# An AdaLN attention and mixture-of-experts kernel: the order around its two batch boundaries, the place of its routed blocks and of the routed tiles' last pass

### What is the reference?

```python
h = _layernorm(x) * (1 + ca) + sa
q, k, v = elu(h @ Wq.T) + 1, elu(h @ Wk.T) + 1, h @ Wv.T
kv = einsum('bhtd,bhte->bhde', k, v)
z = 1.0 / (einsum('bhtd,bhd->bht', q, k.sum(axis=2)) + 1e-06)
x = x + ga * (einsum('bhtd,bhde,bht->bhte', q, kv, z) @ Wo.T)
h = _layernorm(x) * (1 + cb) + sb
logits = (h / max(norm(h), 1e-12)) @ router_w
rw, selected = top_k(softmax(logits), 2);  rw = rw / sum(rw)
out = sum over e of combine[:, e, None] * (h @ Wa[e] @ Wb[e])
x = x + gb * out
```

### What was edited?

VectorE divides the first q of each batch by its denominator before it does other work of the boundary: for tile 0 ahead of the next norm, M's low part, phi of k and a gate; for tile 8 ahead of phi of the last q. The sum of k of the second batch is asked for behind the v projection of the last tile. Step 7 is written out, and its normalisation, routing and table places come later among the first dense tiles. The block table moves from before the tile 8 expert products to step 10; blocks 0 to 22 move to steps 10 to 13, with seven in each of 11 to 13. Each q of the dense stage is transposed in the step ahead of its own, not two ahead. The additions of six first-batch tiles (`finish`) move into steps 14 and 15, with their loads from `parts` behind step 13; those of two remain ahead of the last tile's halves, none behind them.

```diff
@@ -356,10 +356,11 @@
         TABLE = 11
         LOGITS = 2 * P
         TOP2 = 10
-        SLOTS = {9: ((), (), (), (0,)), 10: ((1,), (2, 3), (4,), (5,)), 11: ((6,), (7, 8), (9,), (10,)),
-                 12: ((11,), (12, 13), (14,), (15,)), 13: ((16,), (17, 18), (19,), (20,)), 14: ((21,), (22,), (), ())}
+        SLOTS = {10: ((), (), (), (0, 1)), 11: ((2,), (3, 4), (5, 6), (7, 8)), 12: ((9,), (10, 11), (12, 13), (14, 15)),
+                 13: ((16,), (17, 18), (19, 20), (21, 22))}
         NO_SLOTS = ((), (), (), ())
         LAST_STEP = max(SLOTS)
+        FINISH = {14: ((), (0, 1)), 15: ((2,), (3, 4, 5))}
...
@@ -456,31 +457,30 @@
             sp.wait_ge(attn_mm, TG)
             sp.dma_start(wa_f[:], chunked(wa)).then_inc(wa_in, 16)
             reload_x(TB + 1)
+            reload_x(TB + 2)
+            reload_x(TB + 3)
             for s in range(MBLK - 1):
                 load_meta(s)
-            reload_x(TB + 2)
-            reload_x(TB + 3)
-            for i in range(TB + 1, NT):
+            for i in range(TB + 2, NT):
                 for s in sum(SLOTS.get(i, NO_SLOTS), ()):
                     if s + MBLK - 1 < BLOCKS:
                         load_meta(s + MBLK - 1)
-                if i + 3 < NT:
-                    reload_x(i + 3)
-                if i >= TB + 3:
-                    store(i - 3)
-            in_all(sp, blk_out, BLOCKS)
-            for n in range(TG):
-                load_parts(n)
-            store(NT - 3)
+                if i + 2 < NT:
+                    reload_x(i + 2)
+                store(i - 2)
+                if i == LAST_STEP + 1:
+                    in_all(sp, blk_out, BLOCKS)
+                    for n in range(TG):
+                        load_parts(n)
+            for n in range(TG - 2):
+                store_routed(n)
             store(NT - 2)
-            for n in range(TG // 2):
+            for n in range(TG - 2, TG):
                 store_routed(n)
             for g in range(2):
                 sp.wait_ge(last_out_ready, g + 1)
                 half = cols(g, C // 2)
                 sp.dma_start(out_t[:, NT - 1, half], xq[:, NT - 1, half]).then_inc(out_done, 16)
-            for n in range(TG // 2, TG):
...
+                if i == TG + 2:
+                    for s in range(3):
+                        gather_block(s)
...
-            for i in range(TG):
+            for i in range(TG - 1):
                 step(i)
+            inverse_std_2(TG - 1)
             inverse_std(dense(TG))
+            inverse_norm(TG - 1)
+            inverse_std(dense(TG + 1))
+            inverse_norm(TG)
+            scatter_rows(TG - 2)
+            inverse_norm(TG + 1)
             scatter_rows(TG - 1)
-            inverse_norm(TG)
-            inverse_std(dense(TG + 1))
-            inverse_norm(TG + 1)
-            for s in range(3):
-                gather_block(s)
             inverse_std(dense(TG + 2))
             inverse_norm(TG + 2)
             add_ffn(TG)
-            for s in SLOTS[TG + 1][3]:
-                block_slot(s)
             for i in range(TG + 2, NT):
...
+                copy_v(t)
+                if t == NT - 1:
+                    sum_k_out(1)
                 square_rows(i)
...
                 a, b, c, d = SLOTS.get(i, NO_SLOTS)
                 copy_logits_T(i)
+                if i + 1 < NT:
+                    split_qz(i + 1)
                 exp_gap(i)
                 for s in a:
                     block_slot(s)
-                if i + 2 < NT:
-                    split_qz(i + 2)
...
             mask_kv(0)
-            next_norm(TB + 1, 1)
-            rest_of_m(0)
-            phi_k(TB)
-            floor_gate_row(3)
...
+            def count_rows():
+
+                dve.wait_ge(total_mm, 1)
+                nc.vector.tensor_tensor(ex_count[:], total_ps, base_row[:], ALU.subtract).then_inc(table_step, 1)
+
             def make_tables():
 
                 first = 0
                 blocks = (P, BLOCKS, E)
-                dve.wait_ge(total_mm, 1)
-                nc.vector.tensor_tensor(ex_count[:], total_ps, base_row[:], ALU.subtract).then_inc(table_step, 1)
                 dve.wait_ge(table_step, first + 1)
...
             def step(i):
                 t = i + TB + 1
-                if t <= NT:
-                    phi_q(t - 1)
+                phi_q(t - 1)
                 if t + 1 < NT:
                     statistics(t + 1, xq[:, t + 1, :])
-                if i + 1 == TB:
-                    mask_kv(1)
-                    dve.wait_ge(ksum_ready, B)
                 normalise_q(i + 1)
                 if i >= 1:
                     choose(i - 1)
-                if t < NT:
-                    phi_k(t)
+                phi_k(t)
                 if t + 1 < NT:
                     modulate(t + 1, xq[:, t + 1, :], mods[:, CA, 1, :], mods[:, SA, 1, :])
                 add_attention(i)
                 statistics_2(i)
                 rest_of_qz(i + 1)
                 modulate_2(i)
-                if i >= 1 and i < TB - 1:
+                if i >= 1:
                     end_rows(i - 1)
                     find_slots(i - 1)
                 if t == NT - 2:
                     gate_wo(1)
-                if i == TB - 1:
-                    rest_of_m(1)
-                    end_rows(i - 1)
-                    find_slots(i - 1)
                 if t + 1 < NT:
                     rest_of_hT(t + 1)
 
             def dense_step(i):
                 a, b, c, d = SLOTS.get(i, NO_SLOTS)
+                if i + 1 < NT:
+                    rest_of_qz(i + 1)
+                if i == TG + 2:
+                    make_tables()
+                for n in FINISH.get(i, NO_SLOTS)[0]:
+                    finish(n)
                 top2(i)
                 scale_up(i)
                 for s in a:
                     block_slot(s)
                 if i + 1 < NT:
                     add_attention(i + 1)
-                    between = [lambda: rest_of_qz(i + 2)] if i + 2 < NT else []
-                    norm_2(i + 1, between + [lambda s=s: block_slot(s) for s in b])
+                    norm_2(i + 1, [lambda s=s: block_slot(s) for s in b])
+                for n in FINISH.get(i, NO_SLOTS)[1]:
+                    finish(n)
                 for s in c:
                     block_slot(s)
                 gate_ffn(i - 1)
@@ -1391,51 +1389,64 @@
                     rest_of_hT(dense(i + 1))
                 if i == LAST_STEP:
                     gate_y(BLOCKS - 1)
-                if i + 3 < NT:
-                    normalise_q(i + 3)
+                if i + 2 < NT:
+                    normalise_q(i + 2)
                 rest_of_s(i)
 
             dve.wait_ge(ksum_ready, 1)
             dve.wait_ge(wo_gated, 1)
             normalise_q(0)
+            next_norm(TB + 1, 1)
+            rest_of_m(0)
+            phi_k(TB)
             rest_of_hT(TB + 1)
             rest_of_qz(0)
+            floor_gate_row(3)
             dve.wait_ge(route_consts, ROUTE_CONSTS)
-            for i in range(TG):
+            for i in range(TG - 1):
                 step(i)
 
+            mask_kv(1)
+            dve.wait_ge(ksum_ready, B)
+            normalise_q(TG)
+            choose(TG - 2)
+            add_attention(TG - 1)
+            statistics_2(TG - 1)
+            rest_of_qz(TG)
+            rest_of_m(1)
             normalise_q(TG + 1)
             add_attention(TG)
-            norm_2(TG, (lambda: rest_of_qz(TG + 1), lambda: choose(TG - 1)))
+            statistics(dense(TG), xq[:, TG, :])
+            rest_of_qz(TG + 1)
+            modulate(dense(TG), xq[:, TG, :], mods[:, CB, 1, :], mods[:, SB, 1, :])
+            modulate_2(TG - 1)
+            rest_of_hT(dense(TG))
+            phi_q(NT - 1)
+            end_rows(TG - 2)
+            find_slots(TG - 2)
+            add_attention(TG + 1)
+            norm_2(TG + 1, (lambda: choose(TG - 1),))
             end_rows(TG - 1)
-            find_slots(TG - 1)
-            rest_of_hT(dense(TG))
-            make_tables()
-            add_attention(TG + 1)
-            norm_2(TG + 1)
             top2(TG)
             scale_up(TG)
             rest_of_hT(dense(TG + 1))
+            find_slots(TG - 1)
             normalise_q(TG + 2)
             rest_of_s(TG)
-            rest_of_wb(0)
             top2(TG + 1)
             rest_of_qz(TG + 2)
+            scale_up(TG + 1)
+            add_attention(TG + 2)
+            norm_2(TG + 2, (lambda: rest_of_wb(0),))
             rest_of_wb(1)
+            rest_of_hT(dense(TG + 2))
+            count_rows()
+            gate_ffn(TG)
             normalise_q(TG + 3)
-            add_attention(TG + 2)
-            norm_2(TG + 2)
-            rest_of_qz(TG + 3)
-            scale_up(TG + 1)
-            gate_ffn(TG)
-            for s in SLOTS[TG + 1][3]:
-                block_slot(s)
-            rest_of_hT(dense(TG + 2))
-            normalise_q(TG + 4)
             rest_of_s(TG + 1)
             for i in range(TG + 2, NT):
```

(132 more changed lines are left out.)

### Where does the old version spend its time?

The page is one execution under the profiler, slowest core; times in us unless marked ns, Lnnn a source line. Parts: engine busy times, 40 slices in busy tenths (PEclk is TensorE's granted clock), DMA queues, the critical chain, the costliest instruction groups (busy, mean ns, idle before and its releaser), DMA issues.

```text
span 465.0 us, 6890 instructions
## 1 busy us (share of the span) xinstructions
PE 414.2 (89%) x2131; PEld 332.4 (71%) x2131; DVE 341.2 (73%) x738; ACT 161.1 (35%) x338; POOL 182.7 (39%) x225
## 2 busy tenths in 40 slices
PE   5999998997799999999597769799999999999891
PEld 2677777875678888887375557688788887878681
DVE  7777888878398999999379588675764748546457
ACT  1745554333123333332123322324344243441200
POOL 0134445234153674467153340406447173532210
PEclk9999999999799999999799788999999999999997
DMA  8999000000301211120239112122423335220294
GB/s 282 388 387 385 6 0 0 1 0 1 125 25 45 27 43 43 28 36 34 25 133 296 25 33 60 24 68 96 134 65 118 92 99 157 93 108 1 70 360 182
DMA packets 26225, 47.60 MB, mean 102 GB/s; under 512 B 6541, under 2 KB 6925, under 8 KB 26192
## 3 DMA queue, kind: packets, MB, share of 16 engines
q1 hardware_dynamic: 20848, 34.82, 23.5%
q0 software_dynamic: 4192, 10.26, 7.1%
q10 hardware_dynamic: 1152, 2.10, 1.2%
HBM read 36.51 MB, written 12.50 MB: 105 GB/s over the span
## 4 chain that ended last, share of the span: by engine, by line
PE 45%; DVE 29%; issue 11%; ACT 7%; POOL 7%; DMA 1%; ACTq 0%; POOLq 0%; DVEq 0%; SPq 0%
PE bank L1496 12%; PE bank L1662 5%; PE bank L1704 3%; PE bank L1705 3%; PE bank L1733 2%; PE bank L1724 2%; PE bank L1739 2%; PE bank L1734 2%; DVE bn L999 2%; PE bank L1653 2%; POOL var_eps L523 2%; PE bank L1768 2%; DVE h L1018 2%; DVE den L1133 1%; ACT hT_hi L705 1%
## 5 line engine op out<-in xcount | busy, mean ns | idle before, releaser
L1496 PE MATMUL bank<-w_hi,hT_hi 128*128 128x512 f32 x192 | 57.2, 420 | 0.0
L1496 PE MATMUL bank<-w_hi,hT_lo 128*128 128x512 f32 x192 | 52.4, 395 | 0.4 <-DVE hT_lo L1023 0.4
L1496 PE MATMUL bank<-w_lo,hT_hi 128*128 128x512 f32 x192 | 52.6, 396 | 0.1
L523 POOL TENSOR_SCALAR var_eps<-mean_var 128x1 f32<-128x1 f32 x24 | 14.1, 588 | 84.5 <-DVE mean_var L1002 84.0
L621 POOL DMA_INDIRECT parts<-y_blk,meta_blk x23 | 23.4, 1019 | 58.8 <-DVE y_blk L1252 53.4
L1496 PEld LDWEIGHTS bank<-w_hi,hT_lo 128*128 128x128 f32 x192 | 36.5, 191 | 9.0 <-DVE hT_lo L1023 1.1
L1496 PEld LDWEIGHTS bank<-w_lo,hT_hi 128*128 128x128 f32 x192 | 36.5, 191 | 8.8 <-DVE w_lo L1027 0.5
L1496 PEld LDWEIGHTS bank<-w_hi,hT_hi 128*128 128x128 f32 x192 | 34.0, 192 | 6.5 <-issue 1.4
L544 POOL TENSOR_TENSOR k_acc<-k_acc,k_sb 128x512 f32<-128x512 f32 x14 | 24.2, 1731 | 24.4 <-DVE k_sb L1053 24.4
L1018 DVE SCALAR_TENSOR_TENSOR h<-h,rstd,mods 128x512 f32<-128x512 f32 x24 | 24.5, 1022 | 9.8 <-POOL rstd L525 9.4
L705 ACT ACTIVATE hT_hi<-bank 128x256 fp32r<-128x256 f32 x48 | 15.6, 375 | 43.8 <-PE bank L1496 34.2
(11 more groups left out here) (225 smaller groups left out, 1020.9 us busy)
## 6 DMA issues: line engine op xcount, KB each, us to landing
xq<-x SPq DMA_DIRECT2D x18, 256.0 KB, 3.8
wmod_raw<-wmod SPq DMA_DIRECT2D x4, 1024.0 KB, 15.1
part<-parts SPq DMA_DIRECT2D x16, 256.0 KB, 5.1
out<-xq SPq DMA_DIRECT2D x15, 256.0 KB, 2.7
wmod_raw<-wmod SPq DMA_DIRECT2D x4, 512.0 KB, 5.4
wo_f<-wo SPq DMA_DIRECT2D x2, 1024.0 KB, 10.8
wa_raw<-wa SPq DMA_DIRECT2D x1, 2048.0 KB, 17.3
xq<-x SPq DMA_DIRECT2D x1, 2048.0 KB, 19.9
```

The source lines that it names most:

```text
L523: nc.gpsimd.tensor_scalar(var_eps[:], mean_var[:, 1:2], LN_EPS, None, ALU.add).then_inc(var_ready, 1)
L1496: last = mm(dst, part[:, cols(k)], w_of(k), start=(part is hi and w_of is w_hi_of and k == 0), stop=(part is passes[2][0] and w_of is pass ...
```

### How long did it take before?

| | us |
|---|---|
| median of three runs | 467.03 |
| the profiled execution | 467.25 |
| span of its record | 465.0 |
| TensorE matmul busy | 414.2 (89%) |
| VectorE busy | 341.2 (73%) |
| GpSimd busy | 182.7 (39%) |
| ScalarE busy | 161.1 (35%) |

### Did it help?

The edit saved 4.2% of the run time.

The changed kernel takes 448.0 us (median of four runs, 445.72 to 448.48) against 467.32 us beside it: 0.9582 of before, 95% interval 0.9527 to 0.9637. Forecast were 450 us, 441 to 461. The profiled execution took 448.48 us, with a span of 446.7 us.

The account below looks back on a forecast made before the run. TensorE was taken to set the pace in the dense steps, so only waits and the end could shrink: 5.3 + 4.5 + 3 + 6 - 2, about 17 us off 467.03, gives 450 us, range 441 to 461.

Parts of the forecast that it names:

- The end: Behind TensorE's last product: the half tile's addition becomes the last, without eight more behind it; 5.3 us less, same last store.
- The sum of k: Asked for behind the v projection: a delay of 5 to 6 us covers TensorE's 5.2 us wait; 4.5 us saved.
- The first q: Start of the second stage: dividing it ahead of gate and next norm takes some 3 of TensorE's 5.3 us wait.
- The caution that M, the product of kv and Wo, must still be ready: Start of the second stage: M must still be ready, so not all of the 5.3 us wait goes.
- The stretch up to step 10 and the dense steps: Routing and block table leave the first dense tiles' way, 6 us back; later table and seven-block steps cost 2 us.
- the prediction's warning: Seven-block steps: GpSimd's gathers and scatters might hold each for 5 us, part of 20 us ending the kernel near 469 us.
- its other warning: Step 10 might wait 5 us for its table and first block, part of 20 us ending the kernel near 469 us.

### Why was the prediction right, and which terms of it were not?

**The main cause.** Three waits left the path that sets the end: VectorE's first division by the denominator at the start of the second stage, the sum of k of the second batch, and the additions behind the last half tile. With all three put back in the changed kernel it took 465.75 us, 0.9978 of the kernel before (interval 0.9954 to 1.0002), where the whole change had given 448.0 us and 0.9582. So about 18.5 us hang on these three, and everything else, the later block table, the seven blocks a step and the later routing, gives nothing measurable in sum by itself.

**The end: 5.3 us forecast.** The step was that the last half tile's addition would be the last one. It is: TensorE's last transpose of s to the end took 17.20 us before and takes 10.38, 6.8 us less. With the additions alone put back that stretch took 17.17 us again and the kernel 452.06 us, 4.9 us worse by the ratios. The forecast took off the additions behind the half tile, which was right in mechanism; it left out that the half tile itself had stood behind those of four other tiles. It now waits for TensorE alone, and its addition ends 8.27 us after that transpose began instead of 9.45.

**The sum of k: 4.5 us forecast.** The step was that asking for it behind the v projection delays it by more work than TensorE's wait for it. Right in mechanism, too small. The delay was 6.7 us; the wait of 5.16 us went, and with it the slow products behind it, 5.04 us at a granted clock of 0.53, which cost some 2.4 us more. The stretch is 7.3 us shorter, and with the sum put back alone the kernel took 454.86 us, 7.1 us worse by the ratios. The granted clock in that stretch was 0.85 before and 1.00 after. The Trainium skill, page "TensorE: Matmul & The Clock Gate", section "What's actually happening", says that the gate gives TensorE 1.2 or 2.4 GHz by how busy it has been; the trace agrees: the sum and the four products behind it took 3.58 us behind the wait, at a granted clock of 0.50, and 1.79 us without it, at 1.00.

**The first q: 3 us forecast.** The step was that VectorE divides it ahead of the next norm and a gate, which takes 3 of the 5.3 us that TensorE waited for it. The stretch became 4.9 us shorter; with the old order put back alone the kernel took 451.11 us, 3.2 us worse by the ratios, with overlapping intervals. The caution that M, the product of kv and Wo, must still be ready was needless: TensorE now waits 0.22 us for M's low part. What held the gain below the 5.3 us of the wait was a new one of 2.15 us for the second q; with the old order put back it was gone.

**The stretch up to step 10 and the dense steps: 6 us saved, 2 us lost, forecast.** This is where the sum was wrong. The steps were that routing and the block table leave the way to the first dense tiles, and that the dense steps lose a little to the later table and to GpSimd, which has little room with seven blocks a step. From the attention of tile 7 to step 10 the kernel became 9.8 us faster, of which some 2 are the first block's work and a transpose of q, moved into the dense steps. Waits of 3.3 us for the experts' counts, 2.0 for the first block and 2.0 of 3.3 for s went, and one of 3.6 us for h of tile 8 came. In steps 10 to 15 it became 10.4 us slower: some 2 for that work, and some 8 where 2 were forecast. The term is mis-sized in step 10, not in the seven-block steps. A block costs 2.3 us in the fastest seven-block step as in a five-block step before, and the three seven-block steps together took 2.6 us more than at that price, where the prediction's warning had 5 us each. Step 10 took 28.10 us, where its two blocks and a step without any would make 20.9: there its other warning, 5 us for the table and the first block, came true, with TensorE idle for 5.55 us. The table is ready at 288.03 us, but GpSimd stands until 293.59 for the statistics of tile 11 before it may issue the first gather at 295.30, and TensorE waits. With the gathers moved ahead, the wait for them went and one of 3.39 us for ScalarE took its place; the kernel took 445.87 us, a difference that the intervals don't separate. How much of step 10 could be had by reordering ScalarE too is open.

**Do the three parts need the rest?** In part. Put into the kernel before alone, they gave 453.51 us, 12.9 of the 18.5 us. There the blocks end a step later, six tiles' additions fall into one step, and they delayed a gate for which the first of TensorE's last products waited 3.81 us. The end took 15.39 us instead of 10.38, which is most of what is missing. The loads were not late. So what the blocks' end in step 13 adds is, as far as these runs show, two steps for the additions; whether another order within the one step would have done as well was not tried.

So the direction and the three mechanisms were right, but that 450 us came so close to 448.0 is in part luck: the three waits were worth 18.5 us instead of 12.8 and the rest nothing instead of 4, and the two errors cancelled for the most part.

### What carries over to other kernels?

Lay two records side by side by the same operations of the pacing engine, and size each stretch before any story is told; here two stretches of 10 us cancelled and would have been missed in the sum. A wait of the pacing engine is priced with the clock behind it, which is to be read in more than one record, since it does not fall every time. In-order engines hand a wait on: before an operation is moved ahead on one engine, look at what the next engine's queue has ahead of the operation that uses it.

### What did the runs show of the hardware?

The clock behind a wait cost up to half as much again: with 5.16 us idle, some 2.4 us more were lost in the products after it, at a granted clock of 0.53. It did not fall every time, though. The same wait for h of tile 8, in the changed kernel and in that with the first q put back (TensorE's timeline):

```profile
243.99 1.09 PE L1490 MATMUL bank<-ident,h 128*128 128x128 f32 x4 [3.55 <-DVE h L1019]
244.73 2.06 PE L1505 MATMUL bank<-m_hi,qzT_hi 128*128 128x512 f32 x4
```

```profile
248.46 0.63 PE L1490 MATMUL bank<-ident,h 128*128 128x128 f32 x4 [3.56 <-DVE h L1019]
248.85 1.17 PE L1505 MATMUL bank<-m_hi,qzT_hi 128*128 128x512 f32 x4
```

The granted clock was 0.53 in the 5.75 us from 243.99 in the one, and 1.00 in the 3.24 us from 248.46 in the other. Likewise the 2.15 us wait for the second q was followed by 3.31 us at 0.54 in the changed kernel, and the same wait of 2.14 us by full clock in the run with the gathers moved ahead. What decides it no run here shows. Whole times go with it: of the changed kernel's four runs three took 447.63 to 448.48 us at a mean clock of 0.985, and one 445.72 us at 0.992. So differences of 2 to 4 us between single records need the clock read beside them.

Behind the waits of 3.33 and 1.14 us for the first two gathers of step 10 the first block's eight products took 1.91 us at a granted clock of 0.50, where they take 1.06 us at full clock. An indirect gather of one block occupied GpSimd for 0.95 to 1.57 us and landed a median of 3.8 us after its issue; the first block's transpose started 3.9 us after the first gather was issued.
